# Running-maximum layer of a four-layer graph network: the scan reads the turned rows from PSUM, and a chunk lies over two halves and is stored in two parts

## Chip, cores and metric

The kernel runs on one NeuronCore of one Trainium2 chip. The metric is the device time of one execution in microseconds (us), the median of several runs. Times of single instructions come from one profiled execution.

## What is computed

Four graph layers over 12,500 nodes of 128 features and 200,000 edges (sorted by destination), each followed by a residual sum and a layer norm. The change touches the third only:

```python
def _L2_gnn_ref(x, W, b, edge_index):
    src, dst = (edge_index[0], edge_index[1])
    x_i = x[dst]
    x_j = x[src]
    feat = jnp.concatenate([x_i, x_j - x_i], axis=-1)
    msg = feat @ W.T + b
    out = jax.ops.segment_max(msg, dst, num_segments=x.shape[0])
    return jnp.where(jnp.isfinite(out), out, 0.0)
...
x = _layernorm(x + _L2_gnn_ref(x, L2_gnn_W, L2_gnn_b, edge_index), axis=-1)
```

The part of a message that depends on the destination alone is constant within a segment, so the kernel needs, for each node, the maximum over its edges of `z[src]`, where `z` (`z_rows`, in HBM) is the nodes' features times one half of `W`. That maximum is the work around the change.

## The kernel before

The edges are cut into 196 chunks (`CHUNKS`) of 1024 edges: 128 partitions (`P`) by 8 (`J`). Every layer walks over the chunks, and in each the same first step is a gather: POOL issues 8 indirect DMAs per chunk (line 442, one per `j`), each fetching 128 rows of a table in HBM into `ring`, which has four slots (`RING`) of 8 rows per partition. The indices come through `idx_ring`, loaded by SP one chunk at a time (`stage_idx`). There are five such walks: two for the first layer, then one each (tables `in_x`, `h_rows`, `x_rows`, `z_rows`, `wh_rows`). The walk over `z_rows` is called the edge walk here, the one over `x_rows` ahead of it the third walk.

In the edge walk a chunk `c` in slot `r = c % 4` goes through these steps, each on its engine in program order and tied to the others by semaphores:

1. POOL gathers it, once the store of chunk `c-4` has freed the slot (`row_stored[r]`).
2. SP waits until it has landed (`announce`), stages the indices of `c+4`, loads the start marks of chunk `c+1` (`load_starts`) and stores chunk `c-2` to `max_rows` in HBM (`store_max`, one DMA of 512 KB).
3. PE turns the 8 tiles of 128 x 128 from edges by features to features by edges, into two banks of PSUM (`rows_turn`).
4. ACT copies these 1024 columns to SBUF (`rows_copy`, line 894, into `rowsT`, which lies in the tile `onehot`). The copy reorders: edge `p*8 + j` of the chunk sits in column `j*128 + p` in PSUM and in column `p*8 + j` in SBUF.
5. DVE scans the 1024 columns for a running maximum (`scan_max`, line 1408). The scan has two tensor inputs: `data0` are the start marks (bf16, in `onehot`), which reset the maximum at the first edge of a node, and `data1` the rows. Its result `maxT` lies in the tile `work`, double buffered; the last column of the previous chunk is its initial value.
6. PE turns the result back (`back_turn`, after `rows_turn` of the next chunk), ACT copies it to the slot of `ring` (`back_copy`, line 901), and step 2 of chunk `c+2` stores it.

After the walk POOL waits for all stores, and then gathers the row of the last edge of each node from `max_rows` (line 483).

The order of the instructions is written out by hand; loops run over laps of four chunks. The scans, copies and turns of this walk share no engine with the gathers.

Of the kernel before, what the change touches and what calls it, by code (L numbers as in the profile page):

```python
# [17 lines left out]
P = 128  # L18
D = 128
N_NODES = 12500  # L20
N_EDGES = 200000
J = 8
CHUNK = P * J
CHUNKS = -(-N_EDGES // CHUNK)
# [7 lines left out]
ACC_BLOCKS = BLOCKS + EMPTY  # L32
TURNS = CHUNKS - 1
RING = 4
LAPS = CHUNKS // RING
ROW = D + 2
G = 2
# [12 lines left out]
SAGE1, SAGE2, GIN, EDGE, GAT = range(5)  # L50
# [18 lines left out]
assert SORT_ROWS * SORT_COLS == EDGES and 1 << SORT_BITS == P * SORT_COLS and CONSTS_STEP + 2 < CHUNKS  # L69
assert CHUNKS % RING == 0 and BLOCKS % G == 0 and GROUPS % 2 == 1 and EMPTY >= 0  # L70
assert NODES <= 1 << DST_SHIFT and 1 << BLOCK_SHIFT == P
# [49 lines left out]
def gnn(nc, A, out):  # L121
    fp32, bf16, i32 = mybir.dt.float32, mybir.dt.bfloat16, mybir.dt.int32
    ALU, ACT = mybir.AluOpType, mybir.ActivationFunctionType
    ds = bass.ds

    with ExitStack() as ctx:
# [14 lines left out]
        max_rows = dram("max_rows", (EDGES, D))  # L141
# [9 lines left out]
        key = sb("key", [P, COLS], mybir.dt.int16)  # L151
        ring = sb("ring", [P, RING * J, ROW])
        onehot = sb("onehot", [P, 3, J, P])
        work = sb("work", [P, 2, J * P])
        idx_ring = sb("idx_ring", [P, RING, J], i32)
        pair_ring = sb("pair_ring", [P, RING, J], i32)
# [33 lines left out]
        ps = ctx.enter_context(nc.psum_tensor("ps", [P, 8, 512], fp32))  # L190
# [8 lines left out]
        hot = onehot[:, :, :, :].rearrange("p a j n -> p a (j n)")  # L199
# [4 lines left out]
        work4 = work[:, :, :].rearrange("p a (q f) -> p a q f", f=P)  # L204
        fed_b = work4[:, :, 0:2 * G, :]
        turned_b = work4[:, :, 2 * G:4 * G, :]
        rowsT = hot[:, 0:2, :]
        products = work[:, 0, :].rearrange("p (j n) -> p j n", n=P)
        score = work[:, 1, 0:3 * J].rearrange("p (a j) -> p a j", j=J)
        maxT = work[:, :, :]  # L210
# [20 lines left out]
        def by_chunk(v):  # L231
            return v.rearrange("(c p j) -> p c j", p=P, j=J)

        def as_chunks(v):
            return v.rearrange("p (c j) -> p c j", j=J)

        S = {n: sem(n) for n in """
            samples_loaded keys_loaded edges_loaded marks_loaded consts_loaded iotas ready_consts sort_out sort_in
            sort_flipped sort_turned sorted_out counted_mm tables_mm tabled src_tables_mm src_tabled chunks_here onehot_ready steps_done acc_done
            dve_chain act_chain pool_turn degrees_ready starts_ready starts_out inv_ready var_ready root_ready first_words first_idx_ready words_loaded words_ready sorted_samples  # L240
            col_out cols_out sqrt_in sqrt_out settled normed gin_ready rows_turned rows_copied scanned
            back_turned back_copied p_laid y_padded pick_ready scores_ready weights_ready p_turned p_row p_out p_loaded wa_mm h_ready
            e_ready out_stored inverses_ready lot_out scales_ready lot_centred pool_normed
            """.split()}
        idx_here, gathered, row_stored = (
            [sem(f"{n}{r}") for r in range(RING)] for n in ("idx_here", "gathered", "row_stored"))
# [3 lines left out]
            {n: sem(f"{w}_{n}") for n in ("sage1", "sage2", "gin1", "gin2", "gin3", "edge", "gat")}  # L250
            for w in ("fed", "turned", "copied", "mixed", "used", "stored"))

        idx_src = {q: by_chunk(A["src"]) for q in (SAGE1, SAGE2, GIN, EDGE)}
        idx_src[GAT] = by_chunk(col_dram)
        table = {SAGE1: A["x"], SAGE2: h1_rows, GIN: x1_rows, EDGE: z_rows, GAT: wh_rows}

# [40 lines left out]
        def _(sp):  # L297
            def load(dst, src, s):
                sp.dma_start(dst, src).then_inc(S[s], 16)

            def stage_idx(q, r, c):
                sp.dma_start(idx_ring[:, r, :], idx_src[q][:, ds(c, 1), :].rearrange("p o j -> p (o j)")
                             ).then_inc(idx_here[r], 16)

# [24 lines left out]
            for i in range(RING):  # L329
                at = slice(i * LAPS, (i + 1) * LAPS)  # L330
# [27 lines left out]
                             ).then_inc(starts_here[a], 16)  # L358

            def store_max(r, c):  # L360
                sp.dma_start(max_rows.rearrange("(c p j) f -> c p j f", p=P, j=J)[ds(c, 1), :, :, :]
                             .rearrange("o p j f -> p (o j) f"),
                             ring[:, r * J:(r + 1) * J, 0:D]).then_inc(row_stored[r], 16)

            def edge_chunk(c, lap, r, first=False, refill=True):

# [24 lines left out]
                store_max(c % RING, c)  # L391

            for r in range(RING):
                sp.wait_ge(row_stored[r], 16 * LAPS)

            by_place = by_chunk(sorted_dram.rearrange("e o -> (e o)"))
            load(pair_ring[:, :, :], by_place[:, 0:RING, :], "first_words")
# [37 lines left out]
        def _(pool):  # L435
# [10 lines left out]
            def gathers(q):  # L446
                for r in range(RING):
                    if q != GAT:
                        pool.wait_ge(idx_here[r], 16 * (q * LAPS + 1))
                    gather_chunk(q, r)  # L450
                if q != EDGE:
                    pool.wait_ge(S["src_tabled" if q == GAT else "tabled"], 2)
                with pool.Fori(1, LAPS) as lap:
                    for r in range(RING):
                        pool.wait_ge(idx_here[r], 16 * (q * LAPS + lap + int(q != GAT)))
                        if q == EDGE:

                            pool.wait_ge(row_stored[r], 16 * lap)
                        else:

                            side = int(q == GAT)
                            n = pool.value_load(steps_to[0:1, side, ds((lap - 1) * RING + r, 1)],  # L462
                                                min_val=1, max_val=STEPS)
                            pool.wait_ge(S["steps_done"], n + WALKS_BEFORE[q] * STEPS)  # L464
                        pool.sem_inc(S["pool_turn"], 1)
                        gather_chunk(q, r)
# [7 lines left out]
            gathers(EDGE)  # L474

            for r in range(RING):
                pool.wait_ge(row_stored[r], 16 * LAPS)
            with pool.Fori(0, LOTS // 2) as i:
                for half in range(2):
                    pool.wait_ge(S["pick_ready"], 2 * i + half + 1)  # L480
# [49 lines left out]
        def _(pe):  # L530
# [3 lines left out]
            def turn(o, a):  # L534
                return nc.tensor.transpose(o, a, ident[:, :])  # L535
# [150 lines left out]
            def rows_turn(c, r):  # L686
                pe.wait_ge(S["chunks_here"], c + (EDGE * CHUNKS + 1))
                for j in range(J):
                    last = turn(ps[:, 2 * (r % 2) + j // 4, (j % 4) * P:(j % 4 + 1) * P],
                                ring[:, r * J + j, 0:D])  # L690
                last.then_inc(S["rows_turned"], 1)

            def back_turn(c, r):
                pe.wait_ge(S["scanned"], c + 1)
                for j in range(J):
                    last = turn(ps[:, 4 + 2 * (r % 2) + j // 4, (j % 4) * P:(j % 4 + 1) * P],
                                maxT[:, r % 2, :].rearrange("f (p j) -> f j p", j=J)[:, j, :])
                last.then_inc(S["back_turned"], 1)

            def mix_gat(g, half):  # L700
# [7 lines left out]
            rows_turn(0, 0)  # L708
            for r in range(1, RING):
                rows_turn(r, r)  # L710
                back_turn(r - 1, r - 1)
            with pe.Fori(1, LAPS) as lap:
                for r in range(RING):
                    rows_turn(lap * RING + r, r)
# [15 lines left out]
        def _(act):  # L730
# [66 lines left out]
            for i in range(X_PARTS):  # L797
                at = slice(i * 2 * LOT, (i + 1) * 2 * LOT)
# [90 lines left out]

            looped_dense(copy_turned("edge", G), use_edge, 1)  # L890

            def rows_copy(c, r):
                act.wait_ge(S["rows_turned"], c + 1)
                nc.scalar.copy(rowsT[:, r % 2, :].rearrange("f (p j) -> f j p", j=J),  # L894
                               ps[:, 2 * (r % 2):2 * (r % 2) + 2, :].rearrange("f a (j p) -> f (a j) p", p=P)
                               ).then_inc(S["rows_copied"], 1)

            def back_copy(c, r):
                act.wait_ge(S["back_turned"], c + 1)
                a = 4 + 2 * (r % 2)  # L900
                nc.scalar.copy(ring[:, r * J:(r + 1) * J, 0:D],
                               ps[:, a:a + 2, :].rearrange("p a (j f) -> p (a j) f", f=D)
                               ).then_inc(S["back_copied"], 1)

            rows_copy(0, 0)
            for r in range(1, RING):
                rows_copy(r, r)
                back_copy(r - 1, r - 1)
            with act.Fori(1, LAPS) as lap:
                for r in range(RING):  # L910
                    rows_copy(lap * RING + r, r)
                    back_copy(lap * RING + r - 1, (r - 1) % RING)
            back_copy(CHUNKS - 1, RING - 1)
            root()

            def use_gat(g, half):
# [53 lines left out]
            for half in range(2):  # L970
                at = half * HALF
# [12 lines left out]
        def _(dve):  # L984
            v = nc.vector
# [413 lines left out]
            def scan_max(c, r, lap, first=False):  # L1399

                a = r % 2
                dve.wait_ge(starts_here[a], 16 * (2 * lap + r // 2 + 1))
                if not first:
                    dve.wait_ge(S["scanned"], c)
                    if not isinstance(c, int) or c >= 2:
                        dve.wait_ge(S["back_turned"], c - 1)
                dve.wait_ge(S["rows_copied"], c + 1)
                v.tensor_tensor_scan(out=maxT[:, a, :], data0=starts_b[:, a, :], data1=rowsT[:, a, :],  # L1408
                                     initial=-BIG if first else maxT[:, 1 - a, J * P - 1:J * P],
                                     op0=ALU.min, op1=ALU.max).then_inc(S["scanned"], 1)  # L1410
# [85 lines left out]
            for half in range(2):  # L1496
                at = half * HALF
# [47 lines left out]
```

## Time and profile before

| | us |
|---|---|
| median of 3 runs (lowest, highest) | 11087.77 (11086.64, 11092.31) |
| profiled execution, its own time | 11089.12 |
| span of the profiled execution | 11086.8 |
| POOL busy (71% of the span) | 7839.2 |
| PE matmuls busy (46%) | 5120.4 |
| DVE busy (38%) | 4170.0 |
| ACT busy (18%) | 1960.0 |
| first to last gather start, third walk | 3956.7 to 5912.7 |
| first to last gather start, edge walk | 6490.1 to 8707.3 |

The profiled execution took 1.35 us more than the median of the runs. Its span leaves out 2.3 us that lie around it. An indirect DMA counts as busy on POOL while POOL writes its descriptors; the data moves later, on the DMA engines, and lands after that.

### The profile page before, as it was taken

The numbers are of one execution on the slowest core, as the hardware profiler recorded it, in microseconds if no ns is written. First come the engines' busy times: TensorE is split into PE (matmuls) and PEld (weight loads), VectorE is DVE, ScalarE is ACT, GpSimd is POOL, SyncE is SP. The second block draws the span as 40 slices with busy tenths as digits, with TensorE's granted clock in tenths as the row PEclk, the third lists the DMA queues.
The fourth block names the chain that finished last, engine by engine and source line by source line (L and its number), as shares of the span: only waits on it lengthen the run. The fifth ranks groups of instructions, "written<-read, shape, count | busy, mean of one in ns | idle before, by whom it ended". The sixth has DMA issues, their size and how long they took to land. (4 is left out here: it accounts for less than half of the span.)

```text
span 11086.8 us, 120220 instructions
## 1 busy us (share of the span) xinstructions
PE 5120.4 (46%) x25191; PEld 4630.8 (42%) x25192; DVE 4170.0 (38%) x6588; ACT 1960.0 (18%) x4593; POOL 7839.2 (71%) x7979
## 2 busy tenths in 40 slices
PE   4455566444446654444444653333333144544442
PEld 4444455444445544444443342222222134444442
DVE  4555422222224432222224422222222466666666
ACT  0111111000001100000001212222222134444443
POOL 7777777777777777777772047777777747777776
PEclk7677677666667766666667555555555576676665
DMA  4222222222222222222220024444444242222222
GB/s 92 54 54 54 59 64 64 52 53 53 53 53 63 64 53 53 53 53 53 53 53 18 13 72 117 115 117 115 117 115 118 77 83 54 54 54 54 54 54 50
DMA packets 786699, 735.16 MB, mean 66 GB/s; under 512 B 356340, under 2 KB 633644, under 8 KB 786124
## 3 DMA queue, kind: packets, MB, share of 16 engines
q0 software_dynamic: 254016, 522.34, 19.5%
q1 hardware_dynamic: 463970, 167.72, 6.5%
q10 hardware_dynamic: 68560, 43.12, 1.3%
q8 instruction: 89, 1.46, 0.1%
q14 instruction: 64, 0.52, 0.0%
HBM read 595.55 MB, written 137.01 MB: 66 GB/s over the span
## 5 line engine op out<-in xcount | busy, mean ns | idle before, releaser
L532 PE MATMUL ps<-ring,onehot 128*128 x18880 | 3699.8, 378 | 3858.8 <-SPq L308 2762.3
L532 PEld LDWEIGHTS ps<-ring,onehot 128*128 128x128 f32 x18880 | 3488.2, 286 | 4057.4 <-issue 4057.3
L442 POOL DMA_INDIRECT ring<-z_rows,idx_ring x1568 | 1740.6, 1110 | 1054.0 <-DMA z_rows<-acc 576.4
L442 POOL DMA_INDIRECT ring<-wh_rows,idx_ring x1568 | 1480.8, 944 | 598.3 <-issue 473.9
L442 POOL DMA_INDIRECT ring<-x_rows,idx_ring x1568 | 1479.4, 944 | 495.5 <-issue 477.6
L442 POOL DMA_INDIRECT ring<-h_rows,idx_ring x1568 | 1479.4, 943 | 493.2 <-issue 477.3
L442 POOL DMA_INDIRECT ring<-in_x,idx_ring x1568 | 1485.9, 948 | 478.9 <-issue 476.1
L1029 DVE SCALAR_TENSOR_TENSOR onehot<-key,first_node,ps 128x1024 f32<-128x1024 f32 x1180 | 1508.3, 1278 | 762.6 <-issue 735.4
L1041 DVE TENSOR_TENSOR acc<-acc,ps 128x129 f32 x1180 | 337.3, 286 | 3256.8 <-PE ps L532 3255.4
L1408 DVE TENSOR_TENSOR_SCAN work<-onehot,work 128x1024 f32<-128x1024 bf16 x195 | 458.4, 2351 | 1750.9 <-ACT onehot L894 1750.9
L535 PE MATMUL ps<-ident,ring 128*128 128x128 f32 x1568 | 385.8, 427 | 1518.5 <-SPq L308 1518.5
L535 PEld LDWEIGHTS ps<-ident,ring 128*128 128x128 f32 x1568 | 307.5, 223 | 1589.1 <-SPq L308 1575.0
L938 ACT ACTIVATE onehot<-onehot,work 128x128 f32<-128x128 f32 x2360 | 721.3, 388 | 9.7
L894 ACT COPY onehot<-ps 128x1024 f32<-128x1024 f32 x196 | 395.4, 2018 | 1665.5 <-PE ps L535 1665.5
L535 PE MATMUL ps<-ident,work 128*128 128x128 f32 x2156 | 534.4, 395 | 282.1 <-DVE work L1140 167.5
L535 PEld LDWEIGHTS ps<-ident,work 128*128 128x128 f32 x2156 | 427.7, 215 | 322.9 <-DVE work L1140 169.1
L745 ACT COPY work<-ps 128x256 f32<-128x256 f32 x147 | 54.7, 372 | 2110.9 <-PE ps L535 2071.9
L1085 DVE TENSOR_TENSOR work<-onehot,ps 128x1024 f32<-128x1024 f32 x295 | 360.2, 1221 | 70.1 <-DVE onehot L1029 70.1
L1090 DVE TENSOR_REDUCE work<-work 128x8 f32<-128x1024 f32 x295 | 357.3, 1211 | 0.1
L763 ACT ACTIVATE work<-acc,inv 128x128 f32<-128x128 f32 x196 | 78.7, 401 | 1443.8 <-DVE acc L1041 1347.1
L824 ACT COPY ps<-Y 128x1024 f32<-128x1024 f32 x157 | 162.5, 1035 | 806.3 <-DVE Y L1248 481.9
L935 ACT ACTIVATE work<-work 128x8 f32<-128x8 f32 x295 | 61.5, 209 | 1116.7 <-DVE work L1094 1116.7
(166 smaller groups left out, 3261.4 us busy)
## 6 DMA issues: line engine op xcount, KB each, us to landing
max_rows<-ring SPq DMA_DIRECT2D x196, 512.0 KB, 4.9
onehot<-starts_dram SPq DMA_DIRECT2D x196, 256.0 KB, 3.7
ring<-in_x,idx_ring POOLq DMA_INDIRECT x1568
ring<-h_rows,idx_ring POOLq DMA_INDIRECT x1568
ring<-x_rows,idx_ring POOLq DMA_INDIRECT x1568
ring<-z_rows,idx_ring POOLq DMA_INDIRECT x1568
ring<-wh_rows,idx_ring POOLq DMA_INDIRECT x1568
idx_ring<-in_src SPq DMA_DIRECT2D x784, 4.0 KB
```

What stands on the lines that cost most here:

```text
L442: pool.indirect_dma_start(ring[:, r * J + j, 0:cols], None, table[q], bass.IndirectOffsetOnAxis(idx_ring[:, r, j:j + 1], 0)).then_inc(gath ...
L532: return nc.tensor.matmul(o, lhsT, rhs, start=start, stop=stop)
L535: return nc.tensor.transpose(o, a, ident[:, :])
L763: nc.scalar.mul(fed_b[:, b % 2, 0, :], acc[:, b, 0:D], inv[:, b:b + 1]).then_inc(fed[n], 1)
L824: nc.scalar.copy(halves(sort_ps, stage)[:, :, 1, :], halves(tile, stage)[:, :, 1, :]).then_inc(S["sort_in"], 1)
L894: nc.scalar.copy(rowsT[:, r % 2, :].rearrange("f (p j) -> f j p", j=J), ps[:, 2 * (r % 2):2 * (r % 2) + 2, :].rearrange("f a (j p) -> f (a ...
L938: last = nc.scalar.mul(at, at, score[:, n % 3, j:j + 1])
L1029: return c, v.scalar_tensor_tensor(out=onehot[:, buf, :, :], in0=wide(key[:, ds(c * J, J)], P), scalar=first_node[:, ds(block_of(k, c), 1) ...
L1041: v.tensor_tensor(to, to, ps[:, buf, 0:D + 1], ALU.add).then_inc(S["acc_done"], 1)
L1085: up(v.tensor_tensor(products, onehot[:, buf, :, :], ps[:, P_BANK + buf, 0:P].unsqueeze(1).to_broadcast([P, J, P]), ALU.mult))
L1090: link(v.tensor_reduce(score[:, buf, :], products, mybir.AxisListType.X, ALU.add))
L1408: v.tensor_tensor_scan(out=maxT[:, a, :], data0=starts_b[:, a, :], data1=rowsT[:, a, :], initial=-BIG if first else maxT[:, 1 - a, J * P - ...
```

## The change

The scan takes `data1` from PSUM, where `rows_turn` has put it, and `rows_copy` with its semaphore `rows_copied` is gone. For that the columns must already stand in the order of the edges in PSUM. A transposition writes one `j` of all partitions, and a bank of PSUM holds 512 columns, half a chunk. So the edges are dealt to the partitions in another way in this walk: a chunk is two halves of 512 edges (`HALVES`), and partition `p` holds edges `4p` to `4p+3` (`Q = 4`) of each half. `rows_turn` writes each tile with a step of 4 columns (16 bytes), half a chunk per bank; `back_turn` reads with a step of 4 columns where it read with a step of 8. The indices are staged with two runs of 16 bytes per partition, where it was one of 32, and a chunk is stored by two DMAs of 256 KB, each counting on `row_stored`. `back_turn` has an explicit wait for the `back_copy` of two chunks before.

```diff
-        rowsT = hot[:, 0:2, :]
+        rowsT = ps[:, 0:4, :].rearrange("f (a h) m -> f a (h m)", h=HALVES)
...
             def stage_idx(q, r, c):
+                if q == EDGE:
+                    sp.dma_start(idx_ring[:, r, :].rearrange("p (h q) -> p h q", q=Q),
+                                 by_half_chunk(A["src"])[:, ds(c, 1), :, :].rearrange("p o h q -> p (o h) q")
+                                 ).then_inc(idx_here[r], 16)
+                    return
...
             def store_max(r, c):
-                sp.dma_start(max_rows.rearrange("(c p j) f -> c p j f", p=P, j=J)[ds(c, 1), :, :, :]
-                             .rearrange("o p j f -> p (o j) f"),
-                             ring[:, r * J:(r + 1) * J, 0:D]).then_inc(row_stored[r], 16)
+                for h in range(HALVES):
+                    at = r * J + h * Q
+                    sp.dma_start(max_rows.rearrange("(c h p q) f -> c h p q f", h=HALVES, p=P, q=Q)[ds(c, 1), h, :, :, :]
+                                 .rearrange("o p q f -> p (o q) f"),
+                                 ring[:, at:at + Q, 0:D]).then_inc(row_stored[r], 16)
...
-                            pool.wait_ge(row_stored[r], 16 * lap)
+                            pool.wait_ge(row_stored[r], 16 * HALVES * lap)
...
             def rows_turn(c, r):
                 pe.wait_ge(S["chunks_here"], c + (EDGE * CHUNKS + 1))
                 for j in range(J):
-                    last = turn(ps[:, 2 * (r % 2) + j // 4, (j % 4) * P:(j % 4 + 1) * P],
+                    last = turn(ps[:, 2 * (r % 2) + j // Q, :].rearrange("f (p q) -> f q p", q=Q)[:, j % Q, :],
                                 ring[:, r * J + j, 0:D])
                 last.then_inc(S["rows_turned"], 1)
 
-            def back_turn(c, r):
+            def back_turn(c, r, first=False):
                 pe.wait_ge(S["scanned"], c + 1)
+                if not first:
+                    pe.wait_ge(S["back_copied"], c - 1)
...
-            def rows_copy(c, r):
-                act.wait_ge(S["rows_turned"], c + 1)
-                nc.scalar.copy(rowsT[:, r % 2, :].rearrange("f (p j) -> f j p", j=J),
-                               ps[:, 2 * (r % 2):2 * (r % 2) + 2, :].rearrange("f a (j p) -> f (a j) p", p=P)
-                               ).then_inc(S["rows_copied"], 1)
...
-                dve.wait_ge(S["rows_copied"], c + 1)
+                dve.wait_ge(S["rows_turned"], c + 1)
```

On SP, in the loop of the edge walk, the rows of one chunk before are these (line 302 stages indices, 356 loads the marks, 361 stores; an ISA row is a wait or a register step):

```order
88 L302 ISA [waits gathered2]
89 L302 DMA idx_ring<-in_src 128x8
90 L356 ISA [waits scanned]
91 L356 DMA onehot<-starts_dram 128x1024
92 L361 ISA [waits back_copied]
93 L361 DMA max_rows<-ring 1024x1x128
```

And these now (lines 308, 366 and 373):

```order
94 L308 ISA [waits gathered2]
95 L308 DMA idx_ring<-in_src 128x2x4
96 L366 ISA [waits scanned]
97 L366 DMA onehot<-starts_dram 128x1024
98 L373 ISA [waits back_copied]
99 L373 DMA max_rows<-ring 512x1x128
100 L373 ISA
101 L373 DMA max_rows<-ring 512x1x128
```

The order is the same, with a second store behind the first; nothing stands behind the stores but the wait for the next chunk.

On DVE, in the same loop, two chunks before (the scan is printed under the name of the instruction that carries it):

```order
3866 L1407 REGISTER_ALU [waits back_turned,scanned,starts_here1]
3867 L1408 SCALAR_TENSOR_TENSOR work<-onehot,work 128x1024 [waits rows_copied]
3868 L1402 ISA
3869 L1407 REGISTER_ALU [waits back_turned,scanned,starts_here0]
3870 L1408 SCALAR_TENSOR_TENSOR work<-onehot,work 128x1024 [waits rows_copied]
```

And now:

```order
3866 L1412 REGISTER_ALU [waits back_turned,scanned,starts_here1]
3867 L1413 SCALAR_TENSOR_TENSOR work<-onehot,work,ps 128x1024 [waits rows_turned]
3869 L1412 REGISTER_ALU [waits back_turned,scanned,starts_here0]
3870 L1413 SCALAR_TENSOR_TENSOR work<-onehot,work,ps 128x1024 [waits rows_turned]
```

The scan has `ps` among its inputs where both tensors came from `onehot` (`work` is the one-column initial value), and it waits for PE instead of ACT.

## Rows read from the trace of the kernel before

**Rows 1.** The page: span, busy time by engine, chain that ended last by engine

```profile
span 11086.8 us, 120220 instructions
PE 5120.4 (46%) x25191; PEld 4630.8 (42%) x25192; DVE 4170.0 (38%) x6588; ACT 1960.0 (18%) x4593; POOL 7839.2 (71%) x7979
POOL 10%; issue 5%; DVE 1%; POOLq 1%; PE 0%; DVEq 0%; ACT 0%; DMA 0%; ACTq 0%; SPq 0%
```

**Rows 2.** The page's groups: busy us, mean ns of one, idle before, releaser

```profile
L442 POOL DMA_INDIRECT ring<-z_rows,idx_ring x1568 | 1740.6, 1110 | 1054.0 <-DMA z_rows<-acc 576.4
...
L442 POOL DMA_INDIRECT ring<-x_rows,idx_ring x1568 | 1479.4, 944 | 495.5 <-issue 477.6
...
L442 POOL DMA_INDIRECT ring<-in_x,idx_ring x1568 | 1485.9, 948 | 478.9 <-issue 476.1
L1029 DVE SCALAR_TENSOR_TENSOR onehot<-key,first_node,ps 128x1024 f32<-128x1024 f32 x1180 | 1508.3, 1278 | 762.6 <-issue 735.4
...
L1408 DVE TENSOR_TENSOR_SCAN work<-onehot,work 128x1024 f32<-128x1024 bf16 x195 | 458.4, 2351 | 1750.9 <-ACT onehot L894 1750.9
```

**Rows 3.** Waits within 6600 to 8600 us (edge walk): total us, times, longest

```profile
DVE work L1408 <- ACT onehot L894: 1579.0, 176, 9.1
...
POOL ring L442 <- issue: 430.9, 1414, 0.3
```

**Rows 4.** Line 442 by table: ns min/median/max, first and last start

```profile
L442 POOL DMA_INDIRECT ring<-x_rows,idx_ring x1568: 940/944/961, 3956.7 to 5912.7; - x196
L442 POOL DMA_INDIRECT ring<-z_rows,idx_ring x1568: 938/944/2442, 6490.1 to 8707.3; - x196
```

**Rows 5.** Timeline of one chunk, edge walk: start us, us, what

```profile
7508.44 0.94 POOL L442 DMA_INDIRECT ring<-z_rows,idx_ring  x1 [0.30 <-issue]
...
7509.86 1.97 PE L535 MATMUL ps<-ident,ring 128*128 128x128 f32 x8 [7.94 <-SPq L308]
...
7511.20 0.56 SPq L361 DMA_DIRECT2D max_rows<-ring  x1
...
7511.63 1.91 PE L535 MATMUL ps<-ident,work 128*128 128x128 f32 x8
7511.87 2.02 ACT L894 COPY onehot<-ps 128x1024 f32<-128x1024 f32 x1 [8.51 <-PE ps L535]
7512.19 0.94 POOL L442 DMA_INDIRECT ring<-z_rows,idx_ring  x1 [0.31 <-issue]
...
7513.92 2.35 DVE L1408 TENSOR_TENSOR_SCAN work<-onehot,work 128x1024 f32<-128x1024 bf16 x1 [9.03 <-ACT onehot L894]
7514.69 2.34 POOL L442 DMA_INDIRECT ring<-z_rows,idx_ring  x1 [0.30 <-issue]
...
7521.17 1.97 PE L535 MATMUL ps<-ident,ring 128*128 128x128 f32 x8 [7.63 <-SPq L308]
```

**Rows 6.** Timeline in the third walk: a DVE instruction over a gather's start

```profile
5001.92 1.28 DVE L1029 SCALAR_TENSOR_TENSOR onehot<-key,first_node,ps 128x1024 f32<-128x1024 f32 x1 [0.73 <-issue]
5002.78 0.94 POOL L442 DMA_INDIRECT ring<-x_rows,idx_ring  x1 [0.30 <-issue]
```

**Rows 7.** Timeline in the first walk: another such pair

```profile
132.09 2.29 DVE L1235 TENSOR_TENSOR Y<-Y 98x2048 int32<-98x2048 int32 x1
133.18 2.02 POOL L442 DMA_INDIRECT ring<-in_x,idx_ring  x1 [0.30 <-issue]
```

**Rows 8.** Line 361, the store: us from issue to landing

```profile
DMA to landing us min/median/max: 3.4/4.9/5.5
```

**Rows 9.** Timeline at the end of the edge walk

```profile
8712.78 2.02 ACT L894 COPY onehot<-ps 128x1024 f32<-128x1024 f32 x1 [9.30 <-PE ps L535]
...
8714.83 2.35 DVE L1408 TENSOR_TENSOR_SCAN work<-onehot,work 128x1024 f32<-128x1024 bf16 x1 [9.82 <-ACT onehot L894]
...
8719.25 1.01 ACT L901 COPY ring<-ps 128x1024 f32<-128x1024 f32 x1 [3.60 <-PE ps L535]
...
8724.80 0.94 POOL L483 DMA_INDIRECT ring<-max_rows,pick_idx  x1 [16.54 <-issue]
```

More of the change, by code:

```diff
@@ L34 @@
 RING = 4
+HALVES = 2
+Q = J // HALVES
 LAPS = CHUNKS // RING
@@ L232, in by_chunk, with by_half_chunk @@
             return v.rearrange("(c p j) -> p c j", p=P, j=J)
+        def by_half_chunk(v):
+            return v.rearrange("(c h p q) -> p c h q", p=P, q=Q, h=HALVES)
         def as_chunks(v):
@@ L240, in gnn @@
             dve_chain act_chain pool_turn degrees_ready starts_ready starts_out inv_ready var_ready root_ready first_words first_idx_ready words_loaded words_ready sorted_samples
-            col_out cols_out sqrt_in sqrt_out settled normed gin_ready rows_turned rows_copied scanned
+            col_out cols_out sqrt_in sqrt_out settled normed gin_ready rows_turned scanned
             back_turned back_copied p_laid y_padded pick_ready scores_ready weights_ready p_turned p_row p_out p_loaded wa_mm h_ready
@@ L251, in gnn @@
             for w in ("fed", "turned", "copied", "mixed", "used", "stored"))
-        idx_src = {q: by_chunk(A["src"]) for q in (SAGE1, SAGE2, GIN, EDGE)}
+        idx_src = {q: by_chunk(A["src"]) for q in (SAGE1, SAGE2, GIN)}
         idx_src[GAT] = by_chunk(col_dram)
@@ L393, in _ @@
             for r in range(RING):
-                sp.wait_ge(row_stored[r], 16 * LAPS)
+                sp.wait_ge(row_stored[r], 16 * HALVES * LAPS)
             by_place = by_chunk(sorted_dram.rearrange("e o -> (e o)"))
@@ L476, in _ @@
             for r in range(RING):
-                pool.wait_ge(row_stored[r], 16 * LAPS)
+                pool.wait_ge(row_stored[r], 16 * HALVES * LAPS)
             with pool.Fori(0, LOTS // 2) as i:
@@ L688, in rows_turn @@
                 for j in range(J):
-                    last = turn(ps[:, 2 * (r % 2) + j // 4, (j % 4) * P:(j % 4 + 1) * P],
+                    last = turn(ps[:, 2 * (r % 2) + j // Q, :].rearrange("f (p q) -> f q p", q=Q)[:, j % Q, :],
                                 ring[:, r * J + j, 0:D])
                 last.then_inc(S["rows_turned"], 1)
-            def back_turn(c, r):
+            def back_turn(c, r, first=False):
                 pe.wait_ge(S["scanned"], c + 1)
+                if not first:
+                    pe.wait_ge(S["back_copied"], c - 1)
                 for j in range(J):
                     last = turn(ps[:, 4 + 2 * (r % 2) + j // 4, (j % 4) * P:(j % 4 + 1) * P],
-                                maxT[:, r % 2, :].rearrange("f (p j) -> f j p", j=J)[:, j, :])
+                                maxT[:, r % 2, j // Q * Q * P:(j // Q + 1) * Q * P]
+                                .rearrange("f (p q) -> f q p", q=Q)[:, j % Q, :])
                 last.then_inc(S["back_turned"], 1)
@@ L710, in _ @@
                 rows_turn(r, r)
-                back_turn(r - 1, r - 1)
+                back_turn(r - 1, r - 1, first=r <= 2)
             with pe.Fori(1, LAPS) as lap:
@@ L903, in back_copy @@
                                ).then_inc(S["back_copied"], 1)
[L905 to L908, printed above, removed]
+            for r in range(RING):
+                back_copy(r, r)
             with act.Fori(1, LAPS) as lap:
                 for r in range(RING):
-                    rows_copy(lap * RING + r, r)
-                    back_copy(lap * RING + r - 1, (r - 1) % RING)
-            back_copy(CHUNKS - 1, RING - 1)
+                    back_copy(lap * RING + r, r)
             root()
```

## The prediction, as it was made before the changed kernel ran

> **What bounds the kernel now.** The page's busy line comes first [rows 1]: POOL is busy for 7839.2 of 11086.8 us, more than any other engine, and the chain that ended last, as far as it could be followed back, is POOL and POOL's issue. So the gathers are the first suspect. The groups of the page [rows 2] and the line of the gather by table [rows 4] compare the walks. In the third walk all 1568 gathers take 940 to 961 ns, mean 944. In the edge walk the median is 944 too, but the mean is 1110 and the longest 2442: most gathers are as in the other walk and a few are much longer. The waits of the edge walk [rows 3] say what POOL does between gathers: only "issue", 430.9 us in 1414 pieces of 0.30, never a semaphore. It doesn't wait for a store. DVE on the other hand is idle 9 us of each chunk until the ACT copy comes, and that idleness costs nothing. The edge walk therefore goes at the pace of POOL's own instructions: 2217.2 us from first to last start [rows 4], 11.31 us a chunk, against 1956.0 us or 9.98 us a chunk in the third walk. The difference of 261.2 us is exactly that of the busy times, 1740.6 - 1479.4 [rows 2].
>
> **Which gather is long, and why.** One chunk in order of time [rows 5]: the chunk's sixth gather starts at 7514.69 and takes 2.34 us, 1.40 over the usual. The scan runs from 7513.92 to 7516.27. The gather ends at 7517.03, 0.76 after the scan's end, which is what a gather of 0.94 still has to do once about 0.18 us of it are over. It looks as if the gather needs something shortly after its start that DVE holds for the whole scan. Two other pairs tell what. In the first walk, where there is neither a store of `max_rows` nor a scan, a `tensor_tensor` with both inputs in SBUF runs from 132.09 to 134.38, and the gather that started in it ends at 135.20, 0.82 after it [rows 7]. In the third walk an instruction of line 1029 (one tensor from SBUF, one from PSUM, and a pointer scalar from SBUF) runs from 5001.92 to 5003.20 over the start of a gather at 5002.78, which takes 0.94 [rows 6]. There are 1180 of these in the walks [rows 2], 295 of them beside the 1568 gathers of the third walk, of which none exceeds 961 ns [rows 4]. So the cause is a DVE instruction with two tensors from SBUF, and the changed scan is of the harmless kind: marks from SBUF, rows from PSUM, initial value from SBUF as a pointer.
>
> The Trainium skill (SBUF — State Buffer, "Who interferes with whom") says that a DVE instruction with two SBUF inputs contends with a GpSimd instruction that reads SBUF; with that the trace agrees (2.34 against 0.94 us). But the same section infers that `tensor_tensor` leaves descriptor writing alone, because it takes only the read side of the shared ports. By that the long gather would have another cause and the change would be worth only its tail, a time near 11086; the pair in the first walk, 2.02 against 0.94 us, speaks against it.
>
> **The terms.**
> 1. Gathers: 1568 x (1110 - 944) ns = 261.2 us less, all of it on the path, since POOL waits for nothing else. It is a saving of 1.33 per chunk. Nothing deeper can be saved here: at 944 ns and 0.30 of issue the walk stands where the other walks stand.
> 2. The ACT copy, 2.02 us in each of 196 chunks [rows 5], goes from ACT. In the walk it is hidden behind the gathers. It is on the path once, at the end: turn, copy from 8712.78, scan from 8714.83, turn back, copy until 8720.26, store, and POOL starts again at 8724.80 [rows 9]. The scan starts 2.05 earlier: -2.05.
> 3. The scan's own duration with an input from PSUM isn't in the trace. The nearest rows are line 1029's 1278 ns for 1024 columns with a PSUM input, beside 2292 ns for the 2048 columns of [rows 7], 1.25 and 1.12 ns a column with the fixed part in both. That bounds a penalty to some 0.13 us on 2.35; I take 0.06. Below, a gain isn't excluded, by the same size. It counts once, in the tail. In the walk a scan could take over 8 us before anything waits.
> 4. The turn with a step of 16 bytes in PSUM: the trace has no strided write of PE. The lower bound is nothing. Above, the only strided write of the same 1024 columns is ACT's, 2.02 us against 1.01 for a straight copy [rows 9], a factor of 2. On the turn of 1.97 that would be 2.0 us more. In the walk it is covered: PE has 1.97 + 1.91 us of work in 9.98, so the turn could take 8.0 before PE set the pace. In the tail it would count once. I take 0 and keep 2.0 for the range.
> 5. The second store. A store's issue takes 0.56 us on SP [rows 5], with nothing queued behind it but the wait for the next landing, some 8 us later. The second one is issued about 0.6 later. From its own issue to its landing I allow 4.9, the median of a whole chunk now; the least is 3.4 [rows 8]. Does the slot come free in time? The chunk whose landing releases the turn at 7509.86 lets SP store the one two before at 7511.20. The slot is needed for the chunk after next, whose first gather then starts at 7508.44 + 9.98 = 7518.42. The second part lands at 7511.20 + 0.6 + 4.9 = 7516.7, so 1.7 us are left. The cost in the walk is 0, in the tail +0.6.
> 6. The indices in runs of 16 bytes: they are needed three chunks, about 30 us, later. The explicit wait in `back_turn` is for the copy of the chunk two before; that copy ends some 3 us (1.91 + 1.01, [rows 5, 9]) after its own turn's start, and the turn that now waits starts two chunks after that one, 20 us. Both 0.
>
> Sum: -261.2 - 2.05 + 0.06 + 0.6 = -262.6 us. Against the profiled execution's span of 11086.8 that gives 10824.2; with the same 2.3 us around it, 10826.5. The median of the runs lies 1.35 below this execution, so **10825 us**, 2.4% less.
>
> **The rivals.**
> - *The lock stays (slower).* If the scan holds what the gather needs with a PSUM input as well, the gather is held for longer. The scan would run from 7511.87, where the copy starts now, to 7514.22. The gather that starts at 7512.19 [rows 5] would need it 0.18 later and end at 7514.22 + 0.76 = 7514.98, instead of 7513.13: 1.85 us lost per chunk, not 1.33. That is +0.52 x 196 = +102, less 1.4 in the tail: about **11188**. It decides if a scan over a gather's start stretches it at all, since an earlier scan covers more of one. For it: no scan with a PSUM input is in the trace. Against it: 1180 instructions with the same mix of inputs. 0.05.
> - *The long gather has another cause (no change).* The store's traffic also falls in that time, 7511.20 to 7516.1. Then only the tail is gained, near **11086**. Against it: the pair in the first walk, and an end that follows the scan's by 0.76. 0.03.
> - *The store becomes the wait.* The slot is released too late if the second part lands more than 7.2 us after the first's issue. If two parts landed one after the other, 9.8 us: two chunks then take 1.34 (landing to store) + 9.8 + 11.33 (first gather to landing: 7521.17 - 7508.44 less the 1.40) = 22.5 us, 11.24 a chunk, which gives back 247 of 261: **11072**. Against it: the bytes are the same, and the two overlap. More likely in this case is a landing of 7.5 to 8, a loss of 0 to 80 us. 0.05.
> - *PE's strided writes.* The Trainium skill (PSUM — Partial Sum Buffer, "Specifications (TRN2)") says that any non-contiguous access to PSUM slows matmuls significantly. No row here shows it, and as term 4 has it, only a turn above 8.0 us would change more than the tail. It is inside the chance of the forecast.
>
> **How the numbers follow.** The forecast has 0.87, with its own range from 10818 (no second-store cost, a quicker scan, the spread of the runs before) to 10835: the turn's 2.0, and gathers at the 948 ns mean of the first walk [rows 2], 4 ns x 1568 = 6 us. The range is 10816 to 10850, which takes in the first part of the store's case and leaves out the other rivals, together about 0.12. A measurement of this kernel can tell about 0.2%, 22 us, from no change. Faster 0.92 (the forecast and the store's case), same 0.03, slower 0.05.
>
> **What the next profile would show.** Right: all gathers from `z_rows` near 944 ns, none above 1 us, first to last start 1956 us; the scan at about 2.4 us, starting about 0.04 after the turn; POOL's waits in the walk still only issue; no line of ACT between turn and scan; the first gather from `max_rows` about 1.4 us sooner after the last from `z_rows`. Wrong: one gather a chunk of 2.8 us, ending 0.76 after a scan (the lock stays); one of 2.3 at an unchanged place beside a store; or a wait of POOL for a DMA `max_rows<-ring`.

## The result, and the profile after

The changed kernel takes 10822.85 us (median of 4 runs, 10822.16 to 10823.40) against 11087.60 us of the kernel before on the same chip (4 runs, 11086.64 to 11092.31): a ratio of 0.9762, 95% interval 0.9749 to 0.9774. It is 265 us faster; forecast were 10825 and 263. The profiled execution took 10822.63 us, its span is 10820.5.

The page of the changed kernel, its busy line and the two groups that answer to [rows 1, 2]:

```profile
PE 5100.9 (47%) x25191; PEld 4614.1 (43%) x25192; DVE 4171.3 (39%) x6588; ACT 1595.7 (15%) x4397; POOL 7577.2 (70%) x7979
...
L454 POOL DMA_INDIRECT ring<-z_rows,idx_ring x1568 | 1479.4, 944 | 1054.7 <-DMA z_rows<-acc 576.4
...
L1413 DVE TENSOR_TENSOR_SCAN work<-onehot,work,ps 128x1024 f32<-128x1024 bf16 x195 | 457.7, 2347 | 1493.0 <-PE ps L547 1493.0
```

POOL's busy time fell by 262.0 us, 261.2 of it in the gathers from `z_rows`: mean 944 ns now, as in the third walk. DVE's total is what it was, and so is the scan's duration (2347 ns where it was 2351). ACT lost 364 us, for which nothing waited except behind the last chunk.

The gathers by table in the changed kernel, the answer to [rows 4] (ns min/median/max, first and last start):

```profile
L454 POOL DMA_INDIRECT ring<-x_rows,idx_ring x1568: 938/944/961, 3955.8 to 5911.8; - x196
L454 POOL DMA_INDIRECT ring<-z_rows,idx_ring x1568: 938/944/957, 6489.1 to 8445.9; - x196
```

Not one of 1568 gathers is longer than 957 ns, and first to last start takes 1956.8 us where it took 2217.2.

One chunk in order of time, the answer to [rows 5]:

```profile
7509.37 1.97 PE L547 MATMUL ps<-ident,ring 128*128 128x128 f32 x8 [6.38 <-SPq L318]
...
7510.78 1.30 SPq L373 DMA_DIRECT2D max_rows<-ring  x2
...
7511.38 2.35 DVE L1413 TENSOR_TENSOR_SCAN work<-onehot,work,ps 128x1024 f32<-128x1024 bf16 x1 [7.71 <-PE ps L547]
7511.73 0.95 POOL L454 DMA_INDIRECT ring<-z_rows,idx_ring  x1 [0.30 <-issue]
7512.98 0.94 POOL L454 DMA_INDIRECT ring<-z_rows,idx_ring  x1 [0.30 <-issue]
```

The scan starts 2.01 us after the turn, and two gathers start while it runs, at 7511.73 and 7512.98. Both take their usual time.

What is left of the walk's waits (6600 to 8350 us, total us, times, longest), the answer to [rows 3]:

```profile
DVE work L1413 <- PE ps L547: 1337.6, 175, 8.0
...
POOL ring L454 <- issue: 427.7, 1401, 0.6
POOL ring L454 <- DMA max_rows<-ring: 0.3, 1, 0.3
```

POOL found a slot not yet free a single time, for 0.3 us. The first line is DVE waiting for the next chunk, which costs nothing.

### The profile page after: what moved, and what is told of

Read it like the earlier page. It is cut to its first block and busy times, and to the rows that moved or that the text cites. A ratio compares the mean times of both kernels' runs of the same rounds, so it can differ in the third digit from the quotient of the medians.

```text
span 10820.5 us, 120790 instructions
## 1 busy us (share of the span) xinstructions
PE 5100.9 (47%) x25191; PEld 4614.1 (43%) x25192; DVE 4171.3 (39%) x6588; ACT 1595.7 (15%) x4397; POOL 7577.2 (70%) x7979
## 5 line engine op out<-in xcount | busy, mean ns | idle before, releaser
L454 POOL DMA_INDIRECT ring<-z_rows,idx_ring x1568 | 1479.4, 944 | 1054.7 <-DMA z_rows<-acc 576.4
L454 POOL DMA_INDIRECT ring<-x_rows,idx_ring x1568 | 1479.4, 943 | 495.5 <-issue 477.5
L1413 DVE TENSOR_TENSOR_SCAN work<-onehot,work,ps 128x1024 f32<-128x1024 bf16 x195 | 457.7, 2347 | 1493.0 <-PE ps L547 1493.0
L910 ACT COPY ring<-ps 128x1024 f32<-128x1024 f32 x196 | 198.6, 1014 | 1773.1 <-PE ps L547 1773.1
L1097 DVE TENSOR_TENSOR work<-work,ring 128x8 f32<-128x8 f32 x295 | 51.0, 173 | 475.1 <-SPq L318 424.5
```

The lines of the kernel that those rows point to most:

```text
L454: pool.indirect_dma_start(ring[:, r * J + j, 0:cols], None, table[q], bass.IndirectOffsetOnAxis(idx_ring[:, r, j:j + 1], 0)).then_inc(gath ...
L910: nc.scalar.copy(ring[:, r * J:(r + 1) * J, 0:D], ps[:, a:a + 2, :].rearrange("p a (j f) -> p (a j) f", f=D)).then_inc(S["back_copied"], 1)
```

## Experiments

The theory: shortly after its start (0.18 us) an indirect gather needs something that certain DVE instructions hold until they end, a DVE instruction with two tensors from SBUF being one; the gather then has 0.76 us to go. The main rival is that the ACT copy, its strided write or the big store made the gathers long. Ratios are to runs of the kernel before on the same chip. Where a version is set against the changed kernel, that is its 10823.15 us on another chip, on which the kernel before takes 11083.38; the versions with an additional instruction and with the doubled store ran on one where it takes 11082.39.

The "shortly after its start" can be read from the kernel before as well: in it a scan also starts 0.31 us or more into each of 195 gathers, and none of these is long. This is the one 0.48 us ahead of the scan of 7513.92 [rows 5]:

```profile
7513.44 0.94 POOL L442 DMA_INDIRECT ring<-z_rows,idx_ring  x1 [0.30 <-issue]
```

**The scan from SBUF, nothing else different.** One line of the changed kernel, back to what it was. The scan then reads stale columns, so its maximum is of other data.

```diff
-        rowsT = ps[:, 0:4, :].rearrange("f (a h) m -> f a (h m)", h=HALVES)
+        rowsT = hot[:, 0:2, :]
```

> The changed kernel with one line different: the scan's second tensor comes from SBUF again, without the ACT copy, so it reads whatever stands there (the maximum is of other data). The scan still starts right after the turn and the store is in two parts. Theory (two SBUF tensors on DVE hold the gather until the DVE instruction ends, if it runs 0.18 us after the gather's start, and 0.76 us of the gather are left then): the scan covers 2.01 to 4.36 us after the turn's start, the gather that starts at 2.36 needs it at 2.54 and ends at 5.12 instead of 3.30: +1.82 us a chunk, +355 in all, 11178, slower than the kernel before, with one gather a chunk of 2.77 us. Rival (the ACT copy with its strided write, or the 512 KB store, makes the gather long): both are gone, so 10823 and no long gather.

Measured: 11177.34 us (11173.48 to 11178.34) against 11094.73, a ratio of 1.0074 (1.0058 to 1.0091). The timeline of one chunk in this kernel:

```profile
7499.62 1.97 PE L547 MATMUL ps<-ident,ring 128*128 128x128 f32 x8 [8.12 <-SPq L318]
...
7501.63 2.35 DVE L1413 TENSOR_TENSOR_SCAN work<-onehot,work 128x1024 f32<-128x1024 bf16 x1 [9.45 <-PE ps L547]
7502.00 2.74 POOL L454 DMA_INDIRECT ring<-z_rows,idx_ring  x1 [0.30 <-issue]
```

The gather that starts 2.38 us after the turn is the long one, and it ends at 7504.74, 0.76 after the scan. The rival is out: there is no ACT copy and no 512 KB store here. And the kernel is 0.7% slower than the one before although it has less to do: the scan comes sooner and covers more of one gather. On the average a chunk lost 1.72 us to it (1820.4 us of busy time in the walk less 1483.1 in the third walk of the same profile, over 196), where 1.82 were expected.

**The PSUM operand alone, in the old layout.** The kernel before, with `rowsT` at the banks of the turn and `rows_copy` left out; single store, straight turn. The columns are in another order than the edges, so the maximum runs over the wrong ones.

```diff
-        rowsT = hot[:, 0:2, :]
+        rowsT = ps[:, 0:4, :].rearrange("f (a h) m -> f a (h m)", h=2)
...
-                dve.wait_ge(S["rows_copied"], c + 1)
+                dve.wait_ge(S["rows_turned"], c + 1)
```

> The kernel before with its chunk layout, its straight turn into PSUM, its 32-byte index runs and its single store, but the scan reads PSUM directly and the ACT copy is gone (the columns are then in another order than the edges, so the maximum runs over the wrong ones). Theory: the whole gain comes from the operand's place: 10822 to 10824, all gathers 0.94 us. Rival (part of the gain is the new layout or the store in two parts): well above 10830.

Measured: 10841.14 us in the median, but from 10820.10 to 10844.40 in four runs, against 11094.73 (ratio 0.9773, 0.9757 to 0.9789). The profiled execution is the one at 10820.10, with all gathers from `z_rows` between 940 and 961 ns. So the gain is there without the new layout, but the spread asked for a second look:

> The old chunk layout with its single store and the scan from PSUM (maximum over edges in the wrong order), a second time, because its first four times were spread over 24 us. Theory (layout and second store cost nothing in the walk): within 2 us of the changed kernel on the same chip. Rival (the half layout with 16-byte runs and two stores costs or gives something): a difference of 5 us or more, always to the same side. If the gather's usual duration is 947 ns instead of 944 in a run, all 7840 gathers together make it 24 us longer, whatever the kernel; that would explain the spread of the first run.

Measured: 10820.68 us (5 runs, 10819.43 to 10821.95). The changed kernel ran beside it:

> The changed kernel itself, on one chip with the next two. In the first profile the changed kernel's tail gained 2.0 us behind the last turn, but its last gather landed 4.4 us after its issue ended, against 2.5 in the kernel before. If that is scatter from run to run (the experiments so far show 3.4 to 5.1), the landing differs here too and the whole tail is worth 1 to 2 us; if it is a cost of the change, it is 4.4 again. Time: 2.4% below the kernel before.

Measured: 10823.15 us (5 runs, 10819.82 to 10824.58) against 11083.38 of the kernel before, ratio 0.9764 (0.9751 to 0.9778). The two differ by 2.5 us in the median with overlapping runs. The half layout, the strided turn and the second store together cost 0 to 3 us, and with the one-line version above the gain of 260 is the operand's. The cost of the second store alone was not measured: a version of the changed kernel that stores both halves with one DMA gave no result.

**A copy kept, but straight and shorter.** The changed kernel with an ACT copy ahead of the scan again.

```diff
+            def rows_copy(c, r):
+                act.wait_ge(S["rows_turned"], c + 1)
+                nc.scalar.copy(rowsT[:, r % 2, :].rearrange("f (a m) -> f a m", a=2),
+                               ps[:, 2 * (r % 2):2 * (r % 2) + 2, :]).then_inc(S["rows_copied"], 1)
```

> The changed kernel with its layout and its two stores, but an ACT copy (straight, no strided write) from PSUM to SBUF ahead of the scan, which reads both tensors from SBUF. Theory: the copy takes 1.0 us, the scan covers 3.05 to 5.40 us after the turn's start, the gather that starts at 3.61 needs it at 3.79 and ends at 6.16 instead of 4.55: +1.61 us a chunk, +315, about 11139: slower than the kernel before (+50), though the ACT work is halved and the scan comes a microsecond sooner. Rival (ACT's strided write or the single store was the cause): 10823. A plain view in which a shorter chain a chunk is a gain: below 11088.

Measured: 11143.71 us (11139.04 to 11148.46) against 11094.73, ratio 1.0044 (1.0027 to 1.0060).

```profile
7501.08 1.01 ACT L909 COPY onehot<-ps 128x1024 f32<-128x1024 f32 x1 [8.91 <-PE ps L547]
...
7502.13 2.35 DVE L1422 TENSOR_TENSOR_SCAN work<-onehot,work 128x1024 f32<-128x1024 bf16 x1 [9.28 <-ACT onehot L909]
...
7502.66 2.58 POOL L454 DMA_INDIRECT ring<-z_rows,idx_ring  x1 [0.30 <-issue]
```

The copy takes 1.01 us instead of 2.02, the whole chain of a chunk is a microsecond shorter, and the kernel is 49 us slower than before. The gather ends at 7505.24, again 0.76 after the scan (7504.48). What a shorter chain did here was to move the scan onto an earlier part of a gather. A chunk lost 1.52 us; 1.61 were expected.

**One more DVE instruction ahead of the scan, in three kinds.** All three take 1.22 to 1.23 us at the same place.

```diff
                 dve.wait_ge(S["rows_turned"], c + 1)
+                v.tensor_tensor(hot[:, 1, :], hot[:, 0, :], hot[:, 0, :], ALU.max)
```

> The changed kernel with one more DVE instruction ahead of each scan: a tensor_tensor maximum of 1024 columns, both inputs from SBUF, output to unused SBUF. Theory: it runs 2.01 to 3.23 us after the turn's start, the gather that starts at 2.36 needs it at 2.54 and ends 0.76 after 3.23, at 3.99 instead of 3.30: +0.69 us a chunk, +135, about 10958. A long gather of 1.63 us each chunk. Rival (only the scan does it, or only its length counts): 10824.

Measured: 10957.48 us (10955.84 to 10962.13) against 11082.39, ratio 0.9890 (0.9873 to 0.9906).

The second kind has `rowsT[:, a, :]`, in PSUM, as its second input:

> The same additional instruction at the same place, but its second input is the turned rows in PSUM. Theory: nothing in the walk, 1.2 us in the tail: 10824, all gathers 0.94 us. Rival (any DVE work over a gather's start, or the later scan, holds it): as with both inputs from SBUF, near 10958.

Measured: 10825.88 us (10821.18 to 10828.15), ratio 0.9768 (0.9752 to 0.9785).

The third is `v.tensor_copy(hot[:, 0:2, :], hot[:, 0:2, :])`:

> The same place, but the additional instruction is a DVE copy of 2048 fp32 columns from SBUF onto themselves: one input. If it takes near 1.2 us, it reads two columns a cycle, with both ports; then the theory widened to that says +0.66 us a chunk, +130, about 10953. The theory with two input tensors only says nothing in the walk: 10824. The Trainium skill (SBUF - State Buffer, Who interferes with whom) says that the two-port modes of a copy contend as well.

Measured: 10960.23 us (10958.08 to 10962.26), ratio 0.9891 (0.9875 to 0.9908).

Two rows of each profile, first with both inputs from SBUF:

```profile
7506.13 1.23 DVE L1413 TENSOR_TENSOR onehot<-onehot 128x1024 f32<-128x1024 f32 x1 [7.19 <-PE ps L547]
7506.56 1.62 POOL L454 DMA_INDIRECT ring<-z_rows,idx_ring  x1 [0.30 <-issue]
```

then with one from PSUM:

```profile
7504.35 1.22 DVE L1413 TENSOR_TENSOR onehot<-onehot,ps 128x1024 f32<-128x1024 f32 x1 [6.43 <-PE ps L547]
7504.77 0.94 POOL L454 DMA_INDIRECT ring<-z_rows,idx_ring  x1 [0.30 <-issue]
```

and the copy:

```profile
7506.70 1.23 DVE L1413 COPY onehot<-onehot 128x2048 f32<-128x2048 f32 x1 [7.19 <-PE ps L547]
7507.11 1.63 POOL L454 DMA_INDIRECT ring<-z_rows,idx_ring  x1 [0.30 <-issue]
```

The same operation, the same 1024 columns, the same moment, and 131.6 us between them by one operand's place. Against the changed kernel's 10823.15 it is 134 us more with both inputs in SBUF and 3 with one in PSUM. The walk's busy time says 0.70 us a chunk ((1616.1 - 1479.3) / 196; 0.69 expected). The scan isn't special, and DVE being busy is not enough. The copy has one input and takes 1.23 us for 2048 columns, 0.6 ns each, half of what the `tensor_tensor` needs for one; it holds the gather just as well. The Trainium skill (SBUF — State Buffer, "Who interferes with whom") counts copies in the two-port modes among those that contend with GpSimd; with that the trace agrees, 1.63 against 0.94 us.

**The store twice.** The changed kernel, with each half stored once more to a table that nothing reads.

```diff
-                for h in range(HALVES):
-                    at = r * J + h * Q
-                    sp.dma_start(max_rows.rearrange(...
+                for rows in (max_rows, spare_rows):
+                    for h in range(HALVES):
+                        at = r * J + h * Q
+                        sp.dma_start(rows.rearrange(...
```

> The changed kernel with each half stored a second time, to another table that nothing reads: four stores a chunk of 256 KB. The slot of a chunk is needed 8.6 us after the turn's start whose landing lets SP issue the stores, the first store is issued at 1.4, so there is time up to 7.2 us from the first issue to the last landing. Four issues take 2.6 us and the last part lands 4 us or more after its issue: 6 to 8 us. Theory (the changed kernel's store has near 1.7 us of slack or more): with twice the bytes it is just about used up, 10823 to 10920, with POOL waiting for the store in some chunks. Rival (the slack is already nearly nothing): above 11000. Rival (large slack): 10823 and no wait of POOL for a store.

Measured: 10880.26 us (10878.81 to 10882.72) against 11082.39, ratio 0.9819 (0.9803 to 0.9836), 57 us over the changed kernel. The group of the gather:

```profile
L456 POOL DMA_INDIRECT ring<-z_rows,idx_ring x1568 | 1479.1, 943 | 1109.8 <-DMA z_rows<-acc 576.3
```

Its busy time is unchanged and its idle time is 55 us longer than the changed kernel's 1054.7, 0.28 a chunk. So 1.05 MB of stores a chunk in four parts is just past what the free slot allows, and 0.52 MB in two has room. In the changed kernel the last part lands 2.4 us in the median before the slot's next gather starts, here 0.83, with POOL held up in 108 of 192 chunks. The difference, 1.5 us, is the slack that was left, near the 1.7 that the prediction worked out. The rival in which the store becomes the wait is real, a doubling away.

**The idea once more, behind the walk.** Where the node rows are gathered from the stored maxima, a memset and a `tensor_tensor` with two SBUF inputs run one behind the other in each of 14 lots, and in 13 of them one gather is long. In the changed kernel, for one:

```profile
8493.89 0.81 DVE L1431 MEMSET onehot<- 128x896 f32 x1 [1.73 <-DMA ring<-max_rows,pick_idx]
8494.21 2.27 POOL L495 DMA_INDIRECT ring<-max_rows,pick_idx  x1 [0.30 <-issue]
8494.61 1.07 DVE L1432 TENSOR_TENSOR ps<-ring,Y 128x896 f32<-128x896 f32 x1
```

ACT, idle there, lays the second input in PSUM and writes the zeros instead:

```diff
+            def lay_lot(m, wait=True):
...
+                own = Yn[:, ds(m * LOT, LOT), :]
+                nc.scalar.copy(lot_ps, own).then_inc(S["lot_laid"], 1)
+                nc.scalar.mul(lot_c, own, 0.0).then_inc(S["lot_laid"], 1)
...
-                up(v.memset(lot_c, 0.0))
-                link(v.tensor_tensor(lot_ps, ring[:, half * J:half * J + LOT, 0:D], Yn[:, ds(m * LOT, LOT), :],
-                                     ALU.add))
+                dve.wait_ge(S["lot_laid"], 2 * m + 2)
+                link(v.tensor_tensor(lot_ps, ring[:, half * J:half * J + LOT, 0:D], lot_ps, ALU.add))
```

> The changed kernel, and the same idea used once more behind the walk, where the node rows are gathered from the stored maxima in 14 lots: there a memset and a tensor_tensor with two SBUF inputs each run over a gather's start, and one gather a lot takes 1.7 to 2.3 us instead of 0.94. ACT, idle there, now lays the second input in PSUM and writes the zeros. Theory: 0.75 to 1.3 us less a lot, at most 14 us in all, 10812 on the scale of the changed kernel's 10823; gathers from the maxima all at 0.94 except those that another two-input instruction meets. Rival (the lots go at DVE's pace, its chain of seven instructions, not POOL's): the gathers get short, and the time stays within 3 us.

Measured: 10811.51 us (5 runs, 10811.20 to 10813.65), where the changed kernel beside it had 10823.15 (10819.82 to 10824.58) and the kernel before 11083.38 (ratio to that 0.9754, 0.9741 to 0.9768). No run of the one reaches into those of the other, 11.6 us. The gathers from the maxima and one of their neighbours, in this kernel:

```profile
L495 POOL DMA_INDIRECT ring<-max_rows,pick_idx x98: 938/944/1782, 8461.6 to 8596.9; - x98
```

```profile
8494.41 1.09 DVE L1450 TENSOR_TENSOR X<-X,onehot 128x896 f32 x1
8494.75 1.57 POOL L495 DMA_INDIRECT ring<-max_rows,pick_idx  x1 [0.30 <-issue]
```

First to last start takes 135.3 us; in the changed kernel it took 143.8 (8463.3 to 8607.1). That is 8.5 of the 11.6; the remaining 3 are no more than what two profiles of the kernel before differ by outside this stretch. The longest gather is still 1782 ns, because another two-input instruction, the sum into `X`, now meets one in 6 lots and holds it until 0.82 after its own end. This version beats both kernels.

**The kernel before once more**, to see its last landing:

> The kernel before, one more profile. In its first one the last gather landed 2.5 us after its issue ended, in the nine profiles of the kernels derived from it 3.4 to 5.1. If the landing scatters whatever the kernel, it is above 3 here; if the changes make it later, it is 2.5 again and the tail's gain is truly given back. The turn to the first gather from the maxima takes 14 us either way. Long gathers in the edge walk: mean 1110 ns again.

Measured: 11082.52 us in one run; the mean of the edge walk's gathers is 1108 ns. The landing is told below.

## Why the prediction was right, and its step that missed

**What bounds the walk** was read rightly: POOL's own instructions, of which one in eight was long. That the long one waits for the end of a DVE instruction with two tensors from SBUF, and not for the store or ACT, is shown: with one line that moves the operand back, the walk's gathers are busy for 1820.4 us instead of 1479.4, where the untouched third walk went from 1479.4 to 1483.1 only.

**Term 1**, 261.2 us on the path, came to 261.2 in busy time and 260.4 in first to last start. It is nearly all of the 265. (The product as written, 1568 x 166 ns, is 260.3; 261.2 is the difference of the busy times.)

**Terms 3, 4 and 6** stand. The scan from PSUM takes 2347 ns, 4 less than before, where 60 more were allowed. The turn with a step of 16 bytes costs nothing: the eight of a chunk take 1.97 us as before, and the page's mean is 428 ns a tile.

```profile
L547 PE MATMUL ps<-ident,ring 128*128 128x128 f32 x1568 | 385.9, 428 | 1258.9 <-SPq L318 1258.9
```

The Trainium skill's rule that any non-contiguous access to PSUM slows matmuls significantly (PSUM — Partial Sum Buffer, "Specifications (TRN2)") does not hold for these fp32 transpositions: 428 ns with the step, 427 in the kernel before. The measurement decides.

**Term 5**, the second store, costs nothing in the walk; each part lands 3.9 us after its issue in the median, sooner than the 4.9 allowed. In the tail, from the last turn to the first gather from the maxima, the old layout with its one store takes 11.2 us in both its profiles, the changed kernel 12.0 and 11.3.

**The step that missed is the tail of terms 2 and 5**, -1.4 us together. From the last gather's start to the first gather from the maxima it was 17.5 us [rows 4, 9] and is 17.4 (8445.90 to 8463.27). Behind the last turn the gain is there:

```profile
8451.27 1.97 PE L547 MATMUL ps<-ident,ring 128*128 128x128 f32 x8 [9.04 <-SPq L318]
...
8453.28 2.35 DVE L1413 TENSOR_TENSOR_SCAN work<-onehot,work,ps 128x1024 f32<-128x1024 bf16 x1 [10.37 <-PE ps L547]
...
8463.27 0.94 POOL L495 DMA_INDIRECT ring<-max_rows,pick_idx  x1 [16.42 <-issue]
```

From turn to gather takes 12.00 us here, 14.0 before. But the last gather's issue ended at 8446.85 and its data was taken up at 8451.27, 4.4 us later. In the kernel before that took 2.3 us in the second profile, whose rows are these:

```profile
8703.35 0.94 POOL L442 DMA_INDIRECT ring<-z_rows,idx_ring  x1 [0.30 <-issue]
8706.58 1.57 PEld L535 LDWEIGHTS ps<-ident,ring 128*128 128x128 f32 x8 [8.67 <-SPq L308]
```

The changed kernel's second profile has 4.1, and all the other kernels derived from it or from the one before lie between 3.4 and 5.1. Two profiles of the one and eleven of the others don't overlap, so scatter alone is unlikely, and the variants seem to have something in common. But the tail itself scatters: in the second profile it takes 16.3 us from start to start, where the kernel before had 17.5 and 17.3, so there it did gain 1.0 to 1.2 us. The cause stays open. The two stores are not needed for it (3.4 us in the old layout with its single store), nor is the absence of a copy (3.7 with the straight one). What all the variants share is that the scan comes earlier than in the kernel before and that ACT's strided copy is gone; nothing here tells these apart. It is 2 us of 265.

How close the total came is in part luck. Between the two profiled spans lie 266.3 us: 260.4 in the walk, 0.1 in the tail and 5.8 outside both, for which the forecast has nothing. The changed kernel's first walks ended 1.0 us sooner, and the stretches behind the walk were 2.9 and 1.9 shorter; in the kernel before's second profile these three were already 1.3, 1.3 and 1.2 shorter than in its first, so most of it is scatter between executions. On the other chip the whole gain was 260.2. The forecast of 262.6 lies between.

**The rival that ended slower** was worth writing down. Its price for a lock that stays, with the scan moved forward, was 11188 against the forecast's 10825; the experiment that made it true gave +82.6 over the kernel before, where it said +100, and 1.72 us lost per chunk where it said 1.85. It didn't apply only because one operand was in PSUM.

## What to carry to other kernels

When indirect gathers issued from POOL are the pace of a loop, look at the spread of their durations and not at the mean: a few long ones that end a fixed time after a DVE instruction name the instruction. If it has two inputs in SBUF, give it one in PSUM. Making the chain ahead of it shorter moves it, and can make things worse. And check what the freed pace uses up next: here a slot's store had some 1.5 us to spare.

## What the runs showed of the hardware that was not expected

- Not only two-input instructions hold a gather: the fp32 copy from SBUF to SBUF held it too (1.63 against 0.94 us).
- Whether a memset holds one is open. The gather of 8494.21 would have been past the point at which it can be held, 0.18 us after its start, before the `tensor_tensor` began at 8494.61, and yet it ended 0.80 us after that one's end, so something held it from the memset of 8493.89 on. But a memset of 10.81 us in the kernel before ran over nine gathers and lengthened none:

```profile
3957.47 10.81 DVE L1044 MEMSET acc<- 128x12900 f32 x1 [2.63 <-issue]
```

The answer for line 442 between 3957.8 and 3968.2 us:

```profile
L442 POOL DMA_INDIRECT ring<-x_rows,idx_ring x9: 940/944/947, 3957.9 to 3967.9; - x9
```

No run tells a memset that holds from a `tensor_tensor` that holds already while it waits behind one.
- The Trainium skill (SBUF — State Buffer, "Who interferes with whom") infers that `tensor_tensor` leaves descriptor generation alone, because it takes only the shared pair's read side. With an indirect gather it does not: the gather takes 1.62 us with the second input in SBUF and 0.94 with it in PSUM. That the gather fetches its offsets from SBUF would explain it; no run here separates that from the descriptor writing.
- ACT copies 1024 columns from PSUM into SBUF in 2.02 us with a step of 32 bytes, and in 1.01 straight (the copy kept).
- The gather's usual duration differs from execution to execution: 944 ns in most profiles, 947 in two of those on one chip (the scan from SBUF, the copy kept). Over 7840 gathers that is 24 us. The spread of the first run with the old layout, 10820.10 to 10844.40, has the same size; it had only its fastest run profiled, so that this was the cause isn't shown.
